# Mixed attention and expert kernel: the first half of the second expert stage's head and routing is done beside the last two batches of the message, and its sends come first in the stage

## The chip, the cores and the metric

The kernel runs on one core of a Trainium2 chip. The number that counts is the device time of one execution in microseconds (us). Names of engines in the profile: PE is TensorE, DVE is VectorE, ACT is ScalarE, POOL is GpSimd, SP is SyncE, which here only issues DMAs; PEld is the loading of weights into PE.

## What is computed

There are 4 batches of 1024 tokens of 128 numbers, all float32. Four layers follow each other, each with a layer norm in front and a residual sum behind:

```python
x = x + attention_a(layernorm(x))      # 16 heads of 8, causal
x = x + ffn(layernorm(x))              # experts, below
x = x + message(layernorm(x))          # 16 channels of rank 64, below
x = x + ffn(layernorm(x))              # the same experts once more

def ffn(x):                            # 8 experts, inner size 512
    h = x + LN(x, ln1) @ attn_w.T
    t = LN(h, ln2)
    logits = t @ gate_w.T              # the best two experts of a token, softmax over the two
    return h + sum(share[e] * down[e](silu(gate[e](t)) * up[e](t)) for the two e)

def message(z):                        # per batch and channel c
    u, v = z @ U[c].T / 32, z @ V[c].T / 32          # 1024 x 64
    q = sigmoid(u @ v.T)                             # 1024 x 1024
    return sum((q @ v) @ U[c] + (q.T @ u) @ V[c] for c) / 32
```

## The kernel before, in words

Every phase writes one program for each engine; engines wait for each other on semaphores. The order of the work on an engine is the order in which its function is written. The phases are the attention, the first expert stage (`moe_phase`, names with `f1`), the message (`message_phase`, names with `m_`) and the second expert stage (the same `moe_phase`, names with `f_` or `f2`). Between phases all engines meet.

**The message** goes through 4 batches of 16 channels, 64 in all. `channels` calls one `body` for each: the first and last two channels of a batch are written out, the twelve between them are a loop. In a channel PE makes the forces (`forces`, L2133), ACT takes their sigmoid (L2265), DVE turns it in 32x32 pieces (L2407) for a DMA to assemble, and PE multiplies both forms with the tokens: `onto_targets` (L2146) and `onto_sources` (L2158), each in pieces that lie between the forces of this channel and of the next. Two banks, `unit[0]` and `unit[1]`, are shared by `factors`, `by_token`, `message` and, in channel 1 of a batch, `turn_message`, which transposes the finished message of the batch before (L2187) so that DVE can add it to x (L2434). POOL only splits weights (`message_weights`).

**An expert stage** has 4096 tokens in 32 tiles of 128, in two halves of 16 tiles; each token has two rows to place. For a half, `head` normalises the tiles (ACT), transposes them and multiplies them by a 128x144 matrix (PE, L1391 and L1406) that holds both attn_w and what the gate needs; DVE adds the product to h, takes moments and gets the logits. `route` picks the best two experts, PE counts rows over tokens (`count`), DVE scans the counts (`f_count`), and gives every row its place (`f_row_of`). ACT writes the normalised rows (`keep_rows`). POOL then **sends** a half's rows by 32 indirect DMAs (L1641: 128 rows each, to `sent_rows` in device memory, sorted by expert). The rows are worked off in 71 **blocks** of 128 rows, each of one expert: SP loads a block (L1304; the first 25 blocks need the sends of half 0 only, all others those of half 1 too), PE transposes it, DVE scales it (`f_t`, L1862), PE does gate and up (L1451 to L1453), the four transposes of the inner product (L1462) and down (L1472), and DVE copies the result (`f_y_rows`). POOL **scatters** it by an indirect DMA (L1647) to `back_rows`, from where it is fetched and summed at the end. Four result buffers rotate (`RING`), so a block waits for the scatter of the fourth before it. POOL's own order before is: plain rows of half 0, 32 sends, 14 sends of half 1 (`LEAD`), and then one scatter and one further send by turns until all are sent, and scatters alone after that.

Of the kernel before, what the change touches and what calls it, by code (L numbers as in the profile page):

```python
# [5 lines left out]
F32 = mybir.dt.float32  # L6
# [8 lines left out]
P = 128  # L15
# [18 lines left out]
GTOK = 4  # L34
# [11 lines left out]
HEAD_COLS = DIM + 2 * EXPERTS  # L46

# [1101 lines left out]
def moe_phase(nc, d, k, name, first_time, out_dram=None):  # L1149
# [11 lines left out]
    LEAD = 14  # L1161
    PAIRS = GTOK // 2
    SUM_PARTS = 2 * GROUPS_ALL
    SUMS_FROM, BACK_AFTER, ADDS_FROM, ADDS_PAIR = 18, HALF_NB + 12, HALF_NB + 7, 3
    ZONES = 3
    with ExitStack() as ctx, ExitStack() as phase:
# [9 lines left out]
        def pair(n):  # L1176
# [7 lines left out]
        norm_all = sb("norm_all", [P, ALL, ROW])  # L1184
# [5 lines left out]
        rest, open_rows, jump = (sb(n, [P, EXPERTS]) for n in ("rest", "open_rows", "jump"))  # L1190
        firsts = sb("firsts", [P, ZONES, EXPERTS])
        half_blocks = sb("half_blocks", [P, 1])
# [5 lines left out]
        best, second, first_at = (sb(n, [P, ALL]) for n in ("best", "second", "first_at"))  # L1198
# [16 lines left out]
        landing = [h[:, :], norm_all[:, :, :].rearrange("p t e -> p (t e)")]  # L1215
# [16 lines left out]
        chosen_ready, counts_full, places_ready, table_ready, x_summed = (  # L1232
            sem(n) for n in ("chosen_ready", "counts_full", "places_ready", "table_ready", "x_summed"))
# [48 lines left out]

        @block.sync
        def _(sp):
# [31 lines left out]
            def bring_back(a):  # L1316
# [5 lines left out]
                for g in range(HALF_GROUPS):  # L1322
                    at = a * HALF_TILES + g * GTOK
                    sp.dma_start(landing[a][:, g * TOP * COLS:(g + 1) * TOP * COLS].rearrange("p (t n e) -> p t n e", n=TOP, e=DIM),
# [47 lines left out]
        def _(pe):  # L1372
# [10 lines left out]
            def head(a):  # L1383

                def turn_group(g):
                    pe.wait_ge(norm_ready, g + 1)
                    if g >= 2:

                        pe.wait_ge(normT_ready, g - 1)
# [6 lines left out]
                for i, g in enumerate(mine):  # L1396
                    if g + 1 in mine:
                        turn_group(g + 1)
                    pe.wait_ge(normT_ready, g + 1)
                    for j in range(PAIRS):  # L1400
                        if g:

                            pe.wait_ge(product_free, PAIRS * (g - 1) + j + 1)
# [8 lines left out]
            def count(a):  # L1412

                pe.wait_ge(chosen_ready, a + 1)
                flat = chosen[:, tiles(a), :].rearrange("p t e -> p (t e)")
                pe.matmul(tally[a][:, 0:FLAT], k["below"][:, :], flat, start=True, stop=True)
                pe.matmul(tally[a][:, FLAT:2 * FLAT], k["ones"][:, :], flat, start=True, stop=True)
                pe.matmul(tally[a][:, 2 * FLAT:2 * FLAT + P], k["ones"][:, :], k["below"][:, :], start=True, stop=True).then_inc(counts_full, 1)

            head(0)  # L1420
# [3 lines left out]
            count(0)  # L1424
# [18 lines left out]
            pe.wait_ge(table_ready, 1)  # L1443
# [64 lines left out]
        def _(act):  # L1508
            def normalise(g):
# [4 lines left out]
                if g >= 2:  # L1514
                    act.wait_ge(turn_full, g - 1)
# [1045 lines left out]
```

## Time and profile before

| what | us |
|---|---|
| median of 3 runs (2993.02 to 2996.45) | 2994.54 |
| the profiled execution | 2993.55 |
| its span in the trace | 2991.4 |
| message, first and last turning on VectorE | 1065.1 to 2640.8 |
| second expert stage, start to end of span | 2666.63 to 2991.4 |

Of the profiled execution 2.15 us lie outside the span. In the views below, a row of a timeline is: start in us from the start of the span, duration of the group, engine, line, operation, what is written and read, how many instructions (x), and in brackets how long the engine had been idle before and what ended that.

### The profile page before, as it was taken

The page shows a single profiled execution, that of the slowest core. Times are in us where ns is not written, and L with a number is a line of the kernel's source. Part 1 is how long each engine was busy: PE and PEld are TensorE (multiplying, and loading weights), DVE is VectorE, ACT ScalarE, POOL GpSimd, SP SyncE. Part 2 cuts the span into 40 slices and gives each one's busy share as a digit, 9 for nine tenths or more (in the row PEclk, how much of TensorE's full clock was granted, in tenths as well). Part 3 has the DMA queues.
Part 4 walks back from the last instruction along what each step waited for, and adds up shares of the span by engine and source line. Part 5 has one row for each costly group of instructions (what it writes and reads, how often), then busy time and mean ns, then how long its engine had stood idle before and what let it go on. Part 6 is the DMA issues. An engine that isn't in the chain of part 4 may idle for free. (4 is left out here: it accounts for less than half of the span.)

```text
span 2991.4 us, 53981 instructions
## 1 busy us (share of the span) xinstructions
PE 2695.8 (90%) x18772; PEld 1700.8 (57%) x18772; DVE 1758.5 (59%) x3407; ACT 1488.6 (50%) x2540; POOL 806.2 (27%) x1052
## 2 busy tenths in 40 slices
PE   5999999996389989999999999999999999962997
PEld 3555555664278845555555555555555555542886
DVE  7777777774447745555555555555555555554576
ACT  2665666666344444554445545454454445533443
POOL 4142423222365311111111111111111111115542
PEclk8999999998599989999999999999999999985998
DMA  5400000002224278889888888888888888871222
GB/s 103 78 15 15 15 15 8 15 15 83 56 93 155 74 165 203 203 205 212 196 200 202 205 205 195 199 204 205 206 195 200 202 205 204 205 231 56 60 76 85
DMA packets 200911, 408.52 MB, mean 137 GB/s; under 512 B 45377, under 2 KB 109002, under 8 KB 195242
## 3 DMA queue, kind: packets, MB, share of 16 engines
q1 hardware_dynamic: 192106, 388.50, 55.4%
q0 software_dynamic: 8640, 17.84, 1.8%
q8 instruction: 101, 1.65, 0.2%
q14 instruction: 64, 0.52, 0.1%
HBM read 38.10 MB, written 39.86 MB: 26 GB/s over the span
## 5 line engine op out<-in xcount | busy, mean ns | idle before, releaser
L2407 DVE STREAM_TRANSPOSE m_turned<-m_sig 128x1024 f32<-128x1024 f32 x512 | 613.4, 1227 | 539.4 <-ACT m_sig L2265 434.5
L2265 ACT ACTIVATE m_sig<-m_f_ps 128x1024 f32<-128x1024 f32 x512 | 496.5, 1022 | 315.1 <-PE m_f_ps L2133 315.1
L2146 PE MATMUL m_v_ps<-m_sig,m_tok 128*64 128x512 f32 x2048 | 497.8, 607 | 0.0
L2158 PE MATMUL m_v_ps<-m_sigT,m_tok 128*64 128x256 f32 x4096 | 466.4, 380 | 13.2 <-DMA m_sigT<-m_turned 13.2
L1023 DVE TENSOR_REDUCE a_maxima<-a_bank 128x1 f32<-128x512 f32 (+4 forms) x624 | 366.7, 641 | 121.3 <-PE a_bank L620 70.1
L2133 PE MATMUL m_f_ps<-m_swap,m_own 64*128 64x512 f32 x1536 | 418.4, 405 | 12.1 <-DMA m_swap<-m_own 9.9
L2158 PEld LDWEIGHTS m_v_ps<-m_sigT,m_tok 128*64 128x64 f32 x4096 | 293.1, 137 | 222.2 <-issue 55.2
L2133 PE MATMUL m_f_ps<-m_own,m_swap 64*128 64x512 f32 x1536 | 418.3, 405 | 0.0
L784 ACT ACTIVATE a_prob<-a_bank 128x512 f32<-128x512 f32 (+1 forms) x608 | 321.3, 585 | 191.9 <-PE a_bank L632 188.4
L2313 POOL TENSOR_TENSOR m_own<-m_uv,m_own 128x1024 fp32r<-128x1024 f32 x64 | 152.0, 2375 | 731.4 <-ACT m_own L2250 731.4
L2133 PEld LDWEIGHTS m_f_ps<-m_swap,m_own 64*128 64x128 f32 x1536 | 270.4, 186 | 108.1 <-issue 48.0
L632 PE MATMUL a_bank<-a_qmT,k_apart 128*128 128x512 f32 (+3 forms) x768 | 262.3, 403 | 18.2 <-DVE a_maxima L1023 9.4
L2133 PEld LDWEIGHTS m_f_ps<-m_own,m_swap 64*128 64x128 f32 x1536 | 270.4, 186 | 1.9
L617 PE MATMUL a_bank<-k_apart,a_qT 128*128 128x512 f32 (+3 forms) x768 | 246.8, 383 | 24.5 <-DVE a_maxima L1023 11.4
L2146 PEld LDWEIGHTS m_v_ps<-m_sig,m_tok 128*64 128x64 f32 x2048 | 124.7, 136 | 239.9 <-issue 239.9
L2277 ACT CAST m_v1T_hi<-m_v_ps 128x256 fp32r<-128x256 f32 x128 | 47.7, 373 | 408.4 <-PE m_v_ps L2158 408.4
L1647 POOL DMA_INDIRECT back_rows<-f_y_rows,f_goes_to x142 | 140.8, 992 | 200.4 <-DVE f_y_rows L1874 194.5
L2416 DVE TENSOR_TENSOR m_v1T_lo<-m_v_ps,m_v1T_hi 128x256 fp32r<-128x256 f32 x128 | 54.3, 424 | 220.2 <-ACT m_v1T_hi L2277 220.2
L632 PEld LDWEIGHTS a_bank<-a_qmT,k_apart 128*128 128x128 f32 x768 | 130.1, 195 | 90.3 <-issue 64.3
L617 PEld LDWEIGHTS a_bank<-k_apart,a_qT 128*128 128x128 f32 x768 | 146.3, 201 | 57.3 <-DVE a_maxima L1023 22.7
L2319 POOL COPY m_fin_w<-uv 128x128 f32 (+1 forms) x64 | 18.6, 291 | 581.4 <-PE m_unit L2175 581.4
L1472 PE MATMUL f_y_ps<-f_w_down,f_innerT 128*128 x1136 | 153.5, 279 | 16.6 <-DVE f_y_rows L1874 9.0
(370 smaller groups left out, 4152.8 us busy)
## 6 DMA issues: line engine op xcount, KB each, us to landing
m_sigT<-m_turned SPq DMA_DIRECT2D x2048, 128.0 KB, 2.5
m_swap<-m_own SPq DMA_DIRECT2D x64, 512.0 KB, 4.4
m_swap<-m_own SPq DMA_DIRECT2D x64, 256.0 KB, 5.1
f_t_rows<-f_sent_rows SPq DMA_DIRECT2D x142, 65.0 KB
f_sent_rows<-clear_rows SPq DMA_DIRECT2D x34, 260.0 KB, 8.7
k_apart<-a_kT SPq DMA_DIRECT2D x64, 128.0 KB, 2.4
f_h<-back_rows SPq DMA_DIRECT2D x8, 512.0 KB, 5.9
back_rows<-f_y_rows,f_goes_to POOLq DMA_INDIRECT x142
```

Source lines behind the costliest of these rows:

```text
L617: mm = pe.matmul(out[:, i, :], qT[g % 2][:, qt * P:(qt + 1) * P], k_apart[g % 2][:, h + i, k0:k1], start=(i == 0 or not masked), stop=not ...
L632: mm = pe.matmul(out[:, i, :], k_apart[g % 2][:, h + i, j * P:(j + 1) * P], qmT[g % 2][:, q0:q1], start=True, stop=True)
L784: act.activation(prob[j % 2][:, h:h + heads, prob_cols(j, q0, q1)], src, ACT.Exp).then_inc(u.free(), 1)
L1023: dve.tensor_reduce(maxima[:, qt, h:h + heads, part], src, AX.X, ALU.max).then_inc(u.free(), 1)
L1472: mm = pe.matmul(y_ps[:, 0:DIM], innerT[p][:, ib * P:(ib + 1) * P], w_down[:, ds(e * INTER + ib * DIM, DIM)], start=(ib == 0), stop=(ib == ...
L1647: pool.indirect_dma_start(back_rows[:, :], bass.IndirectOffsetOnAxis(ap=goes_to[n % UNROLL][:, :], axis=0), y_rows[n % RING][:, :], None). ...
L2133: mm = pe.matmul(f_ps[s][:, cols], tile_of(u[rows, :], j + s * SIDE), v[rows, cols], start=start, stop=stop)
L2146: mm = pe.matmul(v2_ps[h * RANK:(h + 1) * RANK, :], tok[p][:, 0, j + s * SIDE, :], sig[j % 2][s][:, h * HALF:(h + 1) * HALF], start=(j == ...
L2158: mm = pe.matmul(v1_ps[h * RANK:(h + 1) * RANK, g * 2 * P:(g + 1) * 2 * P], tok[p][:, 1, jj, :], sigT[g][:, :, 2 * h:2 * h + 2, jj, :].rea ...
L2265: act.activation(sig[j % 2][s][:, :], f_ps[s][:, :], ACT.Sigmoid).then_inc(sig_ready, 1)
L2313: pool.tensor_tensor(own_lo[p][:, :], uv32[:, :], own_hi[p][:, :].bitcast(F32), ALU.subtract).then_inc(lo_ready, 1)
L2407: dve.transpose(turned[g][:, :, q, :, :], sig[j % 2][s][:, :].rearrange("p (t j a) -> p j t a", j=4, a=STACK)).then_inc(turn_ready, 1)
```

## The change

Three things are changed together.

In the message, the channels of batches 2 and 3 are all written out instead of looped. Between their steps stand the pieces of the second expert stage's first half: in batch 2 moments and scales (channels 2, 3), six head steps of 3, 3, 3, 3, 2 and 2 tiles (channels 4 to 9, with the products one channel later), the second norm's moments and scales (11, 12), and the writing of the rows by ACT, two tiles a channel (from 13 on); in batch 3 the pick of the two experts (channel 0), the counting and scan (1), the places (2) and a table of the experts of the first 25 blocks (3). POOL makes the plain rows and adds them up. The sends themselves are not in the message (`EARLY_SENDS` is 0). `message_weights` on POOL does without its two copies. x of these batches is complete by then: only batches 0 and 1 make the first half.

In the second expert stage (`first_half=1`) head, count and route of half 0 are gone. POOL begins with the 32 sends of half 0, waits for the places of half 1, does 4 of its sends instead of 14, and then two sends after each scatter instead of one. DVE does the late moments and the head of half 1 first, picks its experts and takes its counts, and then does the rest of half 1's routing in pieces between the blocks: the scan after block 0, the blocks of the experts after 1, the places after 2, the table after 4 and 5, the shares after 6.

On POOL (`f_sent_rows` is where rows are sent, `back_rows` where results go), the start of the second expert stage before:

```order
L1629 TENSOR_TENSOR f_h<-x,x_mean 128x512
L1637 TENSOR_TENSOR f_h<-f_h,x_rstd 128x512 x2
L1641 DMA f_sent_rows<-f_norm_all,f_row_of 9088x130 x46
L1647 DMA back_rows<-f_y_rows,f_goes_to 9216x128
L1641 DMA f_sent_rows<-f_norm_all,f_row_of 9088x130
```

and after:

```order
L1674 DMA f_sent_rows<-rows,early_rows 9088x130 x32
L1674 DMA f_sent_rows<-f_rows,f_row_of 9088x130 x4
L1680 DMA back_rows<-f_y_rows,f_goes_to 9216x128
L1674 DMA f_sent_rows<-f_rows,f_row_of 9088x130 x2
L1680 DMA back_rows<-f_y_rows,f_goes_to 9216x128
```

The work on `f_h` is gone, the 32 sends stand first, and each scatter has two sends behind it.

On DVE (`f_chosen` marks the picked experts, `f_t` is a block's scaled rows, `f_goes_to` where a block's results go), from the table of half 1 to the first blocks, before:

```order
L1839 TENSOR_SCALAR f_zone<-f_expert_sum 128x71
L1840 TENSOR_TENSOR f_expert_sum<-f_expert_sum,f_zone 128x71
L1841 TENSOR_SCALAR f_code_of<-f_expert_sum 128x71
L1842 TENSOR_SCALAR f_expert_of<-f_expert_sum 1x71
L1849 TENSOR_TENSOR f_second<-f_second,f_best 128x32
L1852 TENSOR_SCALAR share<-ratio 128x32
L1853 RECIPROCAL share<-share 128x32
L1854 TENSOR_TENSOR ratio<-ratio,share 128x32
L1862 TENSOR_SCALAR f_t<-f_t_turn,ln_cols 128x128
L1864 SCALAR_TENSOR_TENSOR f_goes_to<-f_t_rows,f_code_of 128x1
L1867 TENSOR_TENSOR f_t_lo<-f_t,f_t_hi 128x128
```

and after, from the pick on:

```order
L1805 TENSOR_TENSOR f_chosen<-f_pick,f_other 128x128
L1815 COPY f_kept_tallies<-f_y_ps 128x256
L1936 TENSOR_TENSOR second<-second,best 128x32
L1946 TENSOR_SCALAR f_t<-f_t_turn,ln_cols 128x128
L1949 SCALAR_TENSOR_TENSOR f_goes_to<-f_t_rows,early_code 128x1
L1952 TENSOR_TENSOR f_t_lo<-f_t,f_t_hi 128x128
L1946 TENSOR_SCALAR f_t<-f_t_turn,ln_cols 128x128
L1949 SCALAR_TENSOR_TENSOR f_goes_to<-f_t_rows,early_code 128x1
L1952 TENSOR_TENSOR f_t_lo<-f_t,f_t_hi 128x128
L1999 TENSOR_TENSOR f_inner<-f_silu,f_up 128x512
L1824 COPY f_count<-f_kept_tallies 128x128
L1827 COPY f_count<-f_count 128x8
```

The first blocks stood behind the whole routing; now they stand right behind the pick and the taking of the counts, and the scan (`f_count`) follows the first block's inner product.

On PE in the message (`m_f_ps` forces, `m_v_ps` results of targets and sources, `m_unit` the shared banks, `m_z` here the head's tiles), the middle of a channel before:

```order
L2133 MATMUL m_f_ps<-m_own,m_swap 128x512
L2146 MATMUL m_v_ps<-m_sig,m_tok 64x512 x4
L2158 MATMUL m_v_ps<-m_sigT,m_tok 64x256 x16
L2116 MATMUL m_unit<-ident,m_uv 128x64 x2
L2114 MATMUL m_unit<-ident,m_uv 128x64 x14
L2133 MATMUL m_f_ps<-m_swap,m_own 128x512
```

and after, in batch 2, first the place with the transposes (channel 4 of the batch) and then that with the products (channel 5):

```order
L2312 MATMUL m_f_ps<-m_own,m_swap 128x512
L2325 MATMUL m_v_ps<-m_sig,m_tok 64x512 x4
L2266 MATMUL m_unit<-ident,m_z 128x128 x3
L2337 MATMUL m_v_ps<-m_sigT,m_tok 64x256 x16
L2295 MATMUL m_unit<-ident,m_uv 128x64 x2
L2293 MATMUL m_unit<-ident,m_uv 128x64 x14
```

```order
L2312 MATMUL m_f_ps<-m_own,m_swap 128x512
L2325 MATMUL m_v_ps<-m_sig,m_tok 64x512 x4
L2273 MATMUL m_unit<-head_w,m_z 128x144 x3
L2337 MATMUL m_v_ps<-m_sigT,m_tok 64x256 x16
L2312 MATMUL m_f_ps<-m_swap,m_own 128x512
```

Three transposes stand between the targets and the sources of one channel, three head products between those of the next.

The diff, cut to what the work beside the message and the new order of the second stage are made of:

```diff
-    LEAD = 14
+    LEAD = 4 if first_half else 14
+    SENDS_EACH = 1 + first_half
...
+                if first_half and not b:
+                    pe.wait_ge(counts_taken, 1)
...
+                if first_half and b == FULL_NB:
+                    pe.wait_ge(table_ready, 1)
+                src = k["early_expert"] if first_half and b < FULL_NB else expert_of
+                return pe.value_load(src[0:1, b:b + 1], min_val=0, max_val=EXPERTS - 1)
...
+            if first_half:
+                for j in range(EARLY_SENDS, SENT):
+                    send(0, j)
+            else:
+                plain_half()
+                pool.wait_ge(places_ready, 1)
+                pool.wait_ge(norm_kept, HALF_GROUPS)
+                for j in range(SENT):
+                    send(0, j)
+            pool.wait_ge(places_ready, HALVES - first_half)
...
             for n in range(NB):
                 scatter(n)
-                if LEAD + n < SENT:
-                    send(1, LEAD + n)
+                for j in range(LEAD + SENDS_EACH * n, min(LEAD + SENDS_EACH * (n + 1), SENT)):
+                    send(1, j)
...
+            if first_half:
+                late_moments()
+                late_scales()
...
+                if first_half:
+                    choose(a)
+                    take_counts(a)
+                else:
+                    route(a)
...
+                if first_half and b == 0:
+                    counts = scan(1)
+                if first_half and b == 1:
+                    upto = blocks_of(1, counts)
+                if first_half and b == 2:
+                    placed(1, upto)
+                    rows_placed(1)
+                if first_half and b == 4:
+                    table_sums(1)
+                if first_half and b == 5:
+                    table_codes()
+                if first_half and b == 6:
+                    shares()
...
+    ROUTED = BATCH // HALVES
+    STEPS = ((0, 3), (3, 6), (6, 9), (9, 12), (12, 14), (14, 16))
+    SCALED_AT, STEPS_FROM, SECOND_AT, KEPT_FROM = 2, 4, 11, 13
+    COUNT_AT, SENT_FROM = 1, 3
...
+                if b >= ROUTED:
+                    for c in range(CH):
+                        body(b, c, b * CH + c, c % 2)
+                    continue
...
+            def head_turn(m, i):
+                pe.wait_ge(uv_taken, 2 * m + 1)
+                pe.wait_ge(head_normed, i + 1)
+                for j in range(STEPS[i][1] - STEPS[i][0]):
+                    mm = pe.transpose(unit[0][:, j * P:(j + 1) * P], head_norm[:, j * DIM:(j + 1) * DIM], k["ident"][:, :])
+                mm.then_inc(head_turned, 1)
+            def head_products(n, i):
+                pe.wait_ge(msg_added, 2 * (n - 2) + 2)
+                pe.wait_ge(head_normT_ready, i + 1)
+                for j in range(STEPS[i][1] - STEPS[i][0]):
+                    mm = pe.matmul(unit[1][:, j * HEAD_COLS:(j + 1) * HEAD_COLS], head_normT[:, j * P:(j + 1) * P], k["head_w"][:, :],
+                                   start=True, stop=True)
+                mm.then_inc(head_product, 1)
...
                 forces(n, 0, p)
                 if not first(n):
                     onto_targets(n - 1, 3, 1 - p)
+                    if taken is not None:
+                        head_products(n, taken)
+                    if sent_at(b, c, COUNT_AT):
+                        count(n)
                     onto_sources(n - 1, 0, 1 - p)
                 forces(n, 1, p)
                 onto_targets(n, 0, p)
...
+                    pe.wait_ge(head_taken, 2 * taken + 2)
+                if sent_at(b, c, COUNT_AT):
+                    pe.wait_ge(counts_taken, 1)
...
+                if turned is not None:
+                    head_turn(n + 1, turned)
                 if not first(n):
                     onto_sources(n - 1, 1, 1 - p)
+                if turned is not None:
+                    pe.wait_ge(head_normT_ready, turned + 1)
...
+            def head_rows(i):
+                if i:
+                    act.wait_ge(head_turned, i)
+                act.wait_ge(half_scaled, 1)
+                twice = half_columns(0)[2].start
+                for j, t in enumerate(range(*STEPS[i])):
+                    ins = act.activation(head_norm[:, j * DIM:(j + 1) * DIM], k["x"][:, t * DIM:(t + 1) * DIM], ACT.Identity,
+                                         bias=k["x_away"][:, t:t + 1], scale=k["x_rstd"][:, twice + t:twice + t + 1])
...
+            def head_sums(i):
+                t0, t1 = STEPS[i]
+                own = rows0[:, t0:t1, 0:DIM]
+                product = unit[1][:, 0:(t1 - t0) * HEAD_COLS].rearrange("p (t e) -> p t e", e=HEAD_COLS)
+                dve.wait_ge(head_product, i + 1)
+                dve.wait_ge(plain_done, (t1 - 1) // GTOK + 1)
+                dve.tensor_tensor(own, own, product[:, :, 0:DIM], ALU.add).then_inc(head_taken, 1)
+                dve.tensor_copy(raw_logits[:, t0:t1, :], product[:, :, DIM:]).then_inc(head_taken, 1)
...
+            def head_moments(i):
+                dve.wait_ge(head_taken, 2 * i + 2)
+                for t in range(*STEPS[i]):
+                    ins = dve.bn_stats(flat_stats[:, t * 6:(t + 1) * 6], rows0[:, t, 0:DIM])
+                ins.then_inc(head_stats, 1)
```

## Rows read from the trace of the kernel before

**Rows 1.** The profile's page, its part 2: busy tenths in 40 slices.
```profile
PE   5999999996389989999999999999999999962997
```

**Rows 2.** Windows in the message: us, busy time (instructions) by engine, granted clock.
```profile
core 0: us, PE busy (x) PEld busy (x) DVE busy (x) ACT busy (x) POOL busy (x), PEclk, DMA share, GB/s
2106.00:2130.00 24.00, 24.00 (x180) 13.45 (x178) 12.24 (x15) 12.11 (x17) 4.37 (x5) 1.00 0.89 204
2278.00:2304.00 26.00, 24.90 (x188) 14.39 (x188) 15.46 (x25) 11.30 (x17) 4.38 (x5) 1.00 0.87 198
```

**Rows 3.** One line of the message on VectorE: ns, first and last start.
```profile
L2407 DVE STREAM_TRANSPOSE m_turned<-m_sig x512: 1194/1235/1248, 1065.1 to 2640.8; 128x1024 f32<-128x1024 f32 x171
```

**Rows 4.** Timeline of TensorE, a channel 1: start, us, engine line, idle before.
```profile
2293.62 1.09 PE L2187 MATMUL m_unit<-ident,m_msgT 128*128 128x128 f32 x8
2295.82 0.44 PE L2116 MATMUL m_unit<-ident,m_uv 64*128 64x64 f32 x4 [1.10 <-DVE x L2434]
```

**Rows 5.** Timeline of TensorE, second expert stage: head products, four transposes.
```profile
2678.93 1.22 PE L1406 MATMUL f_up<-head_w,f_silu 128*128 128x144 f32 x8 [0.41 <-DVE f_raw_logits L1702]
...
2771.40 0.60 PE L1462 MATMUL f_out<-ident,f_inner 128*128 128x128 f32 x4
```

**Rows 6.** Timeline of GpSimd, second expert stage: sends (L1641) and scatters (L1647).
```profile
2699.27 1.03 POOL L1641 DMA_INDIRECT f_sent_rows<-f_norm_all,f_row_of  x1 [24.59 <-DVE f_row_of L1824]
...
2738.55 0.96 POOL L1641 DMA_INDIRECT f_sent_rows<-f_norm_all,f_row_of  x1 [0.30 <-issue]
...
2765.89 0.95 POOL L1641 DMA_INDIRECT f_sent_rows<-f_norm_all,f_row_of  x1 [0.30 <-issue]
2770.84 0.96 POOL L1647 DMA_INDIRECT back_rows<-f_y_rows,f_goes_to  x1 [3.99 <-DVE f_y_rows L1874]
...
2828.72 0.96 POOL L1647 DMA_INDIRECT back_rows<-f_y_rows,f_goes_to  x1 [1.55 <-DVE f_y_rows L1874]
...
2972.56 0.96 POOL L1647 DMA_INDIRECT back_rows<-f_y_rows,f_goes_to  x1 [0.73 <-DVE f_y_rows L1874]
```

**Rows 7.** Windows of the scatters alone (L1647): us, GpSimd busy (scatters).
```profile
2770.50:2828.50 58.00, 18.18 (x18) 1.00 0.21 58
2828.50:2972.70 144.20, 51.40 (x53) 1.00 0.23 68
```

**Rows 8.** Timeline of VectorE, routing of half 0, no send under way.
```profile
2686.36 0.29 DVE L1753 TENSOR_REDUCE f_best<-f_logits 128x16 f32<-128x128 f32 x1
...
2689.93 0.29 DVE L1766 TENSOR_TENSOR f_chosen<-f_pick,f_other 128x128 f32<-128x128 f32 x1
2691.96 0.29 DVE L1771 COPY f_count<-f_t_turn 128x128 f32<-128x128 f32 x1 [1.74 <-PE f_t_turn L1418]
...
2693.80 0.17 DVE L1783 CAST f_blocks_int<-f_count 128x8 uint32<-128x8 f32 x1
```

**Rows 9.** Timeline of VectorE, routing of half 1, from among the 32 sends on.
```profile
2719.21 0.28 DVE L1753 TENSOR_REDUCE f_best<-f_logits 128x16 f32<-128x128 f32 x1 [1.11 <-issue]
...
2732.55 0.29 DVE L1766 TENSOR_TENSOR f_chosen<-f_pick,f_other 128x128 f32<-128x128 f32 x1 [1.11 <-DVE f_other L1758]
2735.66 0.29 DVE L1771 COPY f_count<-f_y_ps 128x128 f32<-128x128 f32 x1 [2.81 <-issue]
...
2744.50 0.17 DVE L1781 SCALAR_TENSOR_TENSOR f_blocks_int<-f_open_rows,f_count 128x8 uint32<-128x8 f32 x1 [0.39 <-DVE f_count L1775]
...
2748.99 0.18 DVE L1824 CAST f_row_of<-f_row_of 128x32 uint32<-128x32 f32 x1
```

**Rows 10.** Timeline of the second expert stage: starts of both heads, moments, plain rows.
```profile
2666.63 3.19 ACT L1518 ACTIVATE f_inner<-x,x_away,x_rstd 128x128 f32<-128x128 f32 x8 [6.51 <-PEq L128]
...
2673.38 1.63 DVE L1678 BATCH_NORM_STATS2 stats<-x 128x6 f32<-128x128 f32 x8
...
2692.00 3.17 ACT L1518 ACTIVATE f_inner<-x,x_away,x_rstd 128x128 f32<-128x128 f32 x8
...
2697.28 1.63 ACT L1526 ACTIVATE f_h<-x,f_y_away,x_rstd 128x128 f32<-128x128 f32 x4
```

**Rows 11.** Timeline, end of the 14 sends: first block's product, ScalarE and VectorE.
```profile
2756.94 0.79 PE L1451 MATMUL f_gate<-f_w_hi,f_t_lo 128*128 x1 [0.27 <-issue]
...
2766.85 0.59 ACT L1600 COPY f_innerT<-f_out 128x512 f32<-128x512 f32 x1 [5.05 <-issue]
2768.29 0.41 DVE L1862 TENSOR_SCALAR f_t<-f_t_turn,ln_cols 128x128 f32<-128x128 f32 x1 [5.76 <-remote]
```

**Rows 12.** Timeline of ScalarE beside the 32 sends of the first expert stage.
```profile
773.54 0.59 ACT L1546 CAST f_w_hi<-f_out 128x512 fp32r<-128x512 f32 x1 [19.70 <-remote]
```

More of the change, by code:

```diff
@@ L46 @@
 HEAD_COLS = DIM + 2 * EXPERTS
+ZONES = 3
+EARLY_SENDS = 0
 def scattered_by(blocks, i):
@@ L1423, in _ @@
                     turn_weight(c)
-            count(0)
+            if not first_half:
+                count(0)
             if first_time:
@@ L1817, in route @@
                 link(dve.scalar_tensor_tensor(out=place[:, :, :], in0=beyond[:, :, :], scalar=float(P), in1=place[:, :, :], op0=ALU.mult, op1=ALU.add))
-                for n, one in enumerate((ours, others)):
+                for n, one in enumerate((pick[:, mine, :], other[:, mine, :])):
                     ins = dve.tensor_tensor(places_of[:, n, :, :], one, place[:, :, :], ALU.mult)
@@ new lines, in shares, with route @@
+            def shares():
+                dve.wait_ge(table_ready, 1)
+                dve.wait_ge(ratio_ready, 1)
+                link(dve.tensor_scalar(share[:, :], ratio[:, :], 1.0, None, ALU.add))
+                link(dve.reciprocal(share[:, :], share[:, :]))
+                link(dve.tensor_tensor(ratio[:, :], ratio[:, :], share[:, :], ALU.mult))
+            def route(a):
+                choose(a)
+                dve.wait_ge(counts_full, a + 1)
+                upto = blocks_of(a, scan(a))
+                placed(a, upto)
+                rows_placed(a)
+                if a:
+                    table_sums(a)
+                    table_codes()
+                else:
+                    carry(upto)
@@ L1856, in rows_in @@
+            if not first_half:
+                shares()
             def rows_in(b):
@@ L2289, in body @@
                     high_sources(n - 1, 0)
+                if routed_at(b, c, SCALED_AT + 1):
+                    act.wait_ge(half_var, 1)
+                    half_deviations(act, k, 0).then_inc(half_dev, 1)
+                if turned is not None:
+                    head_rows(turned)
+                if routed_at(b, c, SECOND_AT + 1):
+                    act.wait_ge(second_var, 1)
+                    act.activation(rstd2[:, :], spread2[:, :], ACT.Sqrt).then_inc(second_dev, 1)
+                if isinstance(c, int) and 0 <= (b - ROUTED) * CH + c - KEPT_FROM < EARLY // 2:
+                    keep_rows((b - ROUTED) * CH + c - KEPT_FROM)
                 sigmoids(n, 1)
@@ new lines, in route_second, with take_counts @@
+            def route_second():
+                pick_first(other, second[:, 0:EARLY], first_at[:, :])
+                dve.tensor_tensor(chosen, pick, other, ALU.add).then_inc(chosen_ready, 1)
+            def take_counts():
+                dve.wait_ge(counts_full, 1)
+                for i, to in enumerate((earlier_rows, tile_counts)):
+                    dve.tensor_copy(to, unit[1][:, i * ROUTE:(i + 1) * ROUTE].rearrange("p (t e) -> p t e", e=EXPERTS))
+                dve.tensor_copy(k["numbers"][:, :], unit[1][:, 2 * ROUTE:2 * ROUTE + NB]).then_inc(counts_taken, 1)
+                dve.wait_ge(counts_taken, 1)
@@ new lines, in route_places @@
+            def route_places():
+                dve.scalar_tensor_tensor(out=place, in0=over_tiles(firsts[:, 0, :]), scalar=float(P), in1=place, op0=ALU.mult, op1=ALU.add)
+                link(dve.tensor_tensor(beyond, beyond, over_tiles(jump[:, :]), ALU.mult))
+                link(dve.scalar_tensor_tensor(out=place, in0=beyond, scalar=float(P), in1=place, op0=ALU.mult, op1=ALU.add))
+                for i, one in enumerate((pick, other)):
+                    ins = dve.tensor_tensor(places_of[i], one, place, ALU.mult)
+                link(ins)
+                for i in range(TOP):
+                    ins = dve.tensor_reduce(row_of32[:, i, :], places_of[i], AX.X, ALU.add)
+                link(ins)
+                dve.tensor_copy(k["early_rows"][:, :, :], row_of32[:, :, :]).then_inc(places_ready, 1)
```

446 lines of the change are left out of this document (335 added, 111 removed).

## The prediction

> **What bounds the kernel now.** I read the page first, then windows of the message and of the second expert stage, then the timelines of single engines in that stage. On the page, TensorE is nearly always busy, but for a dip near each expert stage's start and end [rows 1]. The reader is to see two regimes.
>
> In the message PE is the bound without a gap: 24.00 us busy of a channel's 24.00, while DVE and ACT have some 12 and POOL 4.4 [rows 2]. From the first to the last turning it is 1575.7 us [rows 3], 24.6 a channel over 64. Anything that is added to PE there lengthens the message by its full time; what is added to the other engines does so only if PE comes to wait for it.
>
> The second stage starts at s = 2666.63 [rows 10]. It has a preparation in which PE does little: the first send goes off at s+32.6, the last of 32 at s+71.9, the first block's product starts at s+90.3 and the first scatter at s+104.2 [rows 6, 11]. Eighteen blocks follow in 57.88 us, 3.22 each, and then 52 more in 143.84, 2.77 each; the last scatter is at s+305.9, 18.8 us ahead of the span's end [rows 6, 7]. One send takes POOL 39.28 / 31 = 1.27 us from start to start [rows 6].
>
> Beside sends, the other engines are late. With none under way, DVE needs 3.86 us from the first step of the pick to its end, steps of some 0.33; among the 32 sends the same steps take 13.6 us [rows 8, 9]. The scan takes 1.84 against 8.8 [rows 8, 9]. ACT and DVE stand still near the end of the 14 sends and go on at 2766.85 and 2768.29, the first of these at the very end of the last send, 2765.89 + 0.95 [rows 6, 11]. In the first stage ACT stood still for 19.7 us beside such sends [rows 12].
>
> **The message part.** Added to PE are 16 head products, at 1.22 / 4 = 0.31 us each [rows 5], 4.9 us; 16 transposes at 0.60 / 4 = 0.15 [rows 5], 2.4; and three small products for the count, no longer than head products, 0.9 at most. That is 8.2 us, all on the path. Then there are 13 places (six turnings, six products, one count) at which PE waits for ACT or DVE to empty a shared bank. Nothing in the trace shows these waits. The nearest is in channel 1, where PE waits 1.10 us for DVE to add the message to x [rows 4]; that channel takes 26.00 us with 24.90 of it busy [rows 2]. I bound a wait by 0 and 1.10. The new ones have other PE work between request and wait (four pieces of targets, or sixteen of sources) where the old has none, so I take nearer 0, 0.3 each, and 3.9 us in all. DVE and ACT get about 2 us more in a channel of 24 where 12 are idle [rows 2], so I cost their own time at nothing; were that cover gone, each head step would cost about 2 us, 12 in all. POOL gains work but has 19 us idle a channel [rows 2]. Writing out the loops gains or loses nothing that I can see, as PE has no gap in the loop. So the message gets 8.2 + 3.9 = **12 us longer**, between 8 and 22.5.
>
> **The start of the second stage.** Removed are the head and the routing of half 0. The first of 32 sends starts at s instead of s+32.6, and the last is out at s + 32 x 1.27 = s+40.6. The rows must still land and be loaded. No row shows that alone: between the last of the 32 sends and the first product lay 18.4 us with the routing in them [rows 6, 11]. I take 4, as only a lower bound hangs on it: s+45 is the earliest start of a block.
>
> DVE's chain before the first block is now: late moments, 2 x 1.63 us of statistics [rows 10] and about 1.7 of short steps, 5.0; then the head and pick of half 1. For half 0 this took, with no send under way, from 2666.63 to 2690.22, 23.6 us [rows 8, 10]. Half 1 also has its plain rows on ACT, four times 1.63 us [rows 10], half of which I count, so 26.9. Then 1.7 to the count's copy [rows 8]. Unhindered that is 33.6 us.
>
> But the 32 sends now lie beside all of it. In the kernel before, half 1's head started at 2692.00, 7.3 us ahead of the sends, and its pick ended at 2732.84 [rows 6, 9, 10]. The sends then had been under way for 33.6 us, and the chain had got on by 26.9 - 7.3 = 19.6 us: a pace of 0.58. After the change 40.6 us of sends bring the chain 23.7 us on; the other 9.9 follow unhindered, and the first block starts at **s+51**. Bounds: s+45 without any hold-up, s+62 if ACT's standstill of 19.7 us [rows 12] came and the rest went at 0.58 (20.9 x 0.58 = 12.1; 21.5 remain).
>
> The places of half 1 come after three blocks (3 x 3.2) and the scan and the placing, 1.84 and 4.7 us [rows 8, 9]: 16 us more, s+67. Four sends, 5.1 us, and the first scatter can go at **s+72** where it went at s+104.2. The engines are then three or four blocks ahead, and stand, since a result buffer comes free only by a scatter.
>
> **Pace of the first blocks.** A block now has one scatter and two sends, for 14 blocks. POOL alone sets 3 x 1.27 = 3.80 us as the least. A scatter and a send took 3.22 [rows 6] where POOL needs 2.53, half as much again is 4.8, the upper bound. I take 4.3: 60.2 us, s+132. Then 56 intervals at 2.77 are 155, s+287; the blocks by which the engines are ahead bring back between 0 and three intervals (8), and I take one, 3. The last scatter is at **s+284** instead of s+305.9: 22 us. The end behind it is not touched. That ACT's plain work and a second Sqrt now lie in the message costs nothing by the idle time above.
>
> **Sum.** 12 - 22 = -10 us. The profiled execution took 2993.55 us (span 2991.4), so **2983.5**; it lies 1 us under the median of the three runs, 2994.54, so the forecast stands for the median as well: 2983.
>
> **A rule on the sends.** ACT's resumption at the end of the last send [rows 11] says that sends hold up more than DVE. The Trainium skill, page "SBUF — State Buffer", section "Who interferes with whom", has it that only the port pair which DVE and GpSimd share causes contention and that PE and ACT never wait on anyone; by it the chain above would lose next to nothing to sends on ACT and PE. This case's trace does not bear that out: ACT stood 19.7 us beside sends in the first stage [rows 12]. It is a rival below, with its own numbers.
>
> **The rivals.**
>
> Sends do not hold the chain up, since they lie ahead of the blocks: first block at s+45, places s+61, first scatter s+66; pace 3.80, s+119; 155 less 8, s+266. That gains 40, less 12: **2966**. For it: single stretches in the sends go at full pace. Against it: the 13.6 us of the pick. Chance 0.12. (By the rule just named the time would be this one.)
>
> The gain is given back by POOL's order: each scatter stands behind two sends, so blocks wait for buffers. Pace 4.8 for 14 blocks, 67.2, no lead: s+139 and s+294. That gains 12, and the message takes 12: **2994**. For it: POOL's scatters already wait behind sends, 2.53 being POOL's time of 3.22. Against: in most of these intervals it waited for DVE's result [rows 6]. A standstill at the start (s+62) with the pace of 4.3 would cost 11 of the 22 and end at the same time. Chance 0.2.
>
> Slower: PE waits for DVE and ACT in the message. If a bank's emptying stands behind a pair of turnings, about 2 x 1.2 us [rows 3], at each of the 13 places, the message gets 8.2 + 13 x 2.4 = 39 us longer, and with the gain of 22 it is **3011**. For it: DVE is busy in blocks of such pairs, and head sums are queued behind them. Against: DVE idles half of a channel. It decides from 1.06 us a wait on, (22 - 8.2) / 13; over 1.5 it is slower by more than 0.2%. Chance 0.13.
>
> The remaining chance is 0.5 for the forecast (2975 to 2989) and 0.05 for mixtures.
>
> **How the numbers follow.** About 0.2%, 6 us, is what a measurement of this kernel can tell from no change. Faster by more: nearly all of the forecast and the first rival, 0.62. Within it: the second rival and the forecast's edge, 0.17. Slower: the third and some of the second, 0.21. The range reaches from the first rival, 2966, to 3002, between the second and the third. The forecast's own range is 2975 to 2989.
>
> **What would show it.** In the trace after, each channel 4 to 10 of batch 2 should be 1 to 2 us longer, with PE waits under 1 us for DVE or ACT; the first send should stand at the second stage's start, the first `f_t` 51 us later (45 to 62), the first scatter at 72, the fourteenth-next at 132, the last at 284. DVE's pick should again show steps of more than 1 us. The prediction is wrong if PE waits over 1.1 us at the new places, if the chain is held for longer than the sends, or if the blocks after the fourteenth are slower than 2.77, by work on DVE that was ahead of them before.

## The result, and the profile after

The changed kernel is slower: 3015.15 us (median of 9 runs, 3006.07 to 3018.16) against 2995.14 us (median of 10), 20 us more by the medians. The ratio is 1.0062 with a 95% interval of 1.0049 to 1.0074, that is 18.6 us more, where the forecast's sum had 10 less; the time lies outside the range. One run of experiment 8, 3104.45 us, fell into the chip's slower state (granted clock 0.865 for 0.95), and the ratios leave it out. The profiled execution took 3005.82 us, its span is 3004.0; it is one of the two quickest of the changed kernel, so its trace shows the places of the loss, and the runs show its size.

In the message, the turning on VectorE (start of its first and last instruction at the end of the row's numbers) answers to [rows 3]:

```profile
L2681 DVE STREAM_TRANSPOSE m_turned<-m_sig x512: 1195/1236/1250, 1063.2 to 2656.8; 128x1024 f32<-128x1024 f32 x171
```

That is 1593.6 us instead of 1575.7, 18 more; 12 were forecast. The batches that were changed account for more than that: from first turning to first turning batch 2 takes 408.1 us for 395.8, and batch 3, to the last turning, 398.5 for 387.3, 23.5 together. The first two batches came out 5.7 shorter in this execution (787.0 for 792.7; in the other kernels' traces they take 787 to 793). Two kinds of wait of TensorE have grown in batch 3 of the message (us in all, times, longest):

```profile
PE m_v_ps L2337 <- DMA m_sigT<-m_turned: 10.7, 9, 6.5
PE m_unit L2295 <- DVE x L2708: 4.0, 1, 4.0
```

The first is the wait for turned pieces, which stands once in each kernel with 6.5 at the message's end; the rest, 4.2 us in eight waits, lies in channels of batch 3, where TensorE got no new work but the count. The second is channel 1, where it was 1.10 [rows 4]. The head's own work is as forecast; three transposes stand in the 0.48 us between the targets and the sources, three products in 0.94 (timeline of TensorE, two places of batch 2; the next row's start ends each):

```profile
1963.69 0.55 PE L2266 MATMUL m_unit<-ident,m_z 128*128 128x128 f32 x3
1964.17 2.16 PE L2337 MATMUL m_v_ps<-m_sigT,m_tok 128*64 128x256 f32 x18
...
1976.70 1.00 PE L2273 MATMUL m_unit<-head_w,m_z 128*128 128x144 f32 x6
1977.64 2.60 PE L2337 MATMUL m_v_ps<-m_sigT,m_tok 128*64 128x256 f32 x22
```

The second expert stage starts at s = 2683.48. GpSimd's timeline there, with first and last send of half 0, first of half 1, and first, fifteenth and last scatter, answers to [rows 6]:

```profile
2684.08 1.01 POOL L1674 DMA_INDIRECT f_sent_rows<-rows,early_rows  x1 [23.82 <-POOLq L130]
...
2723.26 0.96 POOL L1674 DMA_INDIRECT f_sent_rows<-rows,early_rows  x1 [0.30 <-issue]
2760.02 0.96 POOL L1674 DMA_INDIRECT f_sent_rows<-f_rows,f_row_of  x1 [35.80 <-DVE f_row_of L1882]
...
2765.18 0.96 POOL L1680 DMA_INDIRECT back_rows<-f_y_rows,f_goes_to  x1 [0.30 <-issue]
...
2830.51 0.96 POOL L1680 DMA_INDIRECT back_rows<-f_y_rows,f_goes_to  x1 [2.89 <-DVE f_y_rows L1959]
...
2985.83 0.96 POOL L1680 DMA_INDIRECT back_rows<-f_y_rows,f_goes_to  x1 [0.74 <-DVE f_y_rows L1959]
```

Counted from s, the first scatter is at 81.7 (72 forecast), the fifteenth at 147.0 (132) and the last at 302.4 (284; 305.9 before). The stage gains 3.6 us, not 22. VectorE and ScalarE beside the 32 sends show why (`remote` in a bracket stands where the trace does not name what ended the wait):

```profile
2712.49 0.42 DVE L1740 TENSOR_TENSOR f_h<-f_h,f_up 128x256 f32<-128x256 f32 x1 [15.09 <-remote]
...
2722.23 0.42 DVE L1740 TENSOR_TENSOR f_h<-f_h,f_up 128x256 f32<-128x256 f32 x1 [9.22 <-remote]
...
2737.78 0.28 DVE L1792 TENSOR_REDUCE best<-f_logits 128x16 f32<-128x128 f32 x1
...
2741.34 0.29 DVE L1805 TENSOR_TENSOR f_chosen<-f_pick,f_other 128x128 f32<-128x128 f32 x1
...
2743.52 0.40 DVE L1946 TENSOR_SCALAR f_t<-f_t_turn,ln_cols 128x128 f32<-128x128 f32 x1
```

```profile
2729.26 0.78 ACT L1584 ACTIVATE f_silu<-f_gate,ident,below 128x512 f32<-128x512 f32 x1 [22.96 <-remote]
```

ScalarE stands still for 23 us, to 6 us after the last send's start. What it then takes are the last transposes of the head, and TensorE's records have them long before:

```profile
2698.05 0.60 PE L1406 MATMUL f_gate<-ident,f_inner 128*128 128x128 f32 x4
```

From their end to ScalarE's step are 30.6 us; in experiment 3 below, with no send beside them, the same two steps are 2.9 us apart. So by the trace's records (an end on TensorE is modelled there) the time goes by in the hand-over from TensorE, in no instruction of either engine. What holds the hand-over up no run here shows.

The head is not through when the sends are; its pick then runs at full speed, 3.85 us as in [rows 8], and the first block starts at s+60.0, not s+51. The windows of the scatters answer to [rows 7]: fourteen blocks take 65.3 us, 4.67 each (4.3 forecast), at a granted clock of TensorE of 0.82 of its full speed, and the 56 intervals after them 155.3, 2.77 each, as forecast.

```profile
2765.00:2830.40 65.40, 13.41 (x14) 0.82 0.19 57
2830.40:2986.80 156.40, 55.74 (x57) 1.00 0.22 64
```

### The profile page after: what moved, and what is told of

Its sections match the earlier page's. It is cut to its first block and busy times, and to the rows that moved or that the text cites. A ratio compares the mean times of both kernels' runs of the same rounds, so it can differ in the third digit from the quotient of the medians.

```text
span 3004.0 us, 53036 instructions
## 1 busy us (share of the span) xinstructions
PE 2706.4 (90%) x18770; PEld 1697.5 (57%) x18770; DVE 1754.3 (58%) x3418; ACT 1495.8 (50%) x2546; POOL 805.7 (27%) x1176
## 5 line engine op out<-in xcount | busy, mean ns | idle before, releaser
L2555 POOL TENSOR_TENSOR m_passed<-ones 128x1 f32<-128x1 f32 x64 | 12.3, 193 | 569.3 <-PE m_unit L2354 569.3
```

## The experiments

Each kernel was run on a chip together with the kernel before; ratios are to that. Chips differ by some us (medians of the kernel before: 2991 to 2995).

**1. The channels of batches 2 and 3 written out, nothing else.**

```diff
+                if b >= BATCH // HALVES:
+                    for c in range(CH):
+                        body(b, c, b * CH + c, c % 2)
+                    continue
```

> The kernel before with nothing changed but that the channels of batches 2 and 3 are written out instead of looped (24 channels more than before are written out). Theory W, a written-out channel costs about 0.5 us more than a looped one because the turned pieces reach TensorE later: 24 x 0.5 = 12 us slower than before, about 3007. Rival H, the message is longer only by the head's own work and its waits: no change, 2995 within 3.

Measured: 3007.24 us, ratio 1.0039 (1.0026 to 1.0052): 11.7 us slower. Theory W holds; what the forecast took for nothing is a little over half of the message's cost. In the trace TensorE, with the same 5604 products from the first turning of batch 2 to that of the last channel of batch 3, waits longer for turned pieces (us in all, times, longest; the kernel before, then this one):

```profile
PE m_v_ps L2158 <- DMA m_sigT<-m_turned: 1.6, 4, 0.5
```

```profile
PE m_v_ps L2162 <- DMA m_sigT<-m_turned: 13.2, 21, 1.0
```

**2. The changed message, the second stage as before.**

```diff
-        moe_phase(nc, d, k, "f2", False, out, first_half=1)
+        moe_phase(nc, d, k, "f2", False, out)
```

> The changed message, followed by the second expert stage as it was before, which does the first half's head and routing again (so its numbers differ: x already holds the first half's sums). Both W and H: the whole cost of the message is here and no gain, so it is slower than the changed kernel by what the new stage gains: 3.5 us by the changed kernel's trace, about 3018; 22 by the forecast, about 3037.

Measured: 3016.98, ratio 1.0074 (1.0061 to 1.0087): 22 us slower than before. The changed stage therefore gains the difference to 1.0062, 3.6 us, as the trace above says; the intervals of the two overlap, so it is the trace that carries the point.

**3. The sends of half 0 in the message.**

```diff
-EARLY_SENDS = 0
+EARLY_SENDS = 32
-    COUNT_AT, SENT_FROM = 1, 3
+    COUNT_AT, SENT_FROM = 1, 4
...
+                if b == ROUTED + 1 and c >= SENT_FROM:
+                    for j in range(3 * (c - SENT_FROM), min(3 * (c - SENT_FROM) + 3, EARLY_SENDS)):
+                        send(j)
```

> The changed kernel with the 32 sends of the first half put into batch 3 of the message, three a channel from channel 4 on. Theory S, the sends hold up the head of half 1: with none beside it the first scaled rows stand at s+34 to s+36 instead of s+60, the first scatter at s+56, the last at about s+277 instead of s+302, a gain of 25 over the changed kernel less what the sends cost the message (0 to 17 us, the second if they hold its engines as they held the head before): 2990 to 3007. Rival, the weights that are loaded at the stage's start hold the head up: the first scaled rows stay at s+55 to s+60, 3015 or slower.

Measured: 2988.61, ratio 0.9979 (0.9971 to 0.9988), 6 us faster than before and some 25 faster than the changed kernel. That is a little under the range expected: the places in the stage each came 3 to 5 us earlier than theory S had them. The stage (s = 2696.30) in its trace, first scaled rows, first send of half 1, first, fifteenth and last scatter:

```profile
2727.70 0.41 DVE L1946 TENSOR_SCALAR f_t<-f_t_turn,ln_cols 128x128 f32<-128x128 f32 x1
```

```profile
2744.22 1.01 POOL L1674 DMA_INDIRECT f_sent_rows<-f_rows,f_row_of  x1 [71.93 <-DVE f_row_of L1882]
...
2749.39 1.52 POOL L1680 DMA_INDIRECT back_rows<-f_y_rows,f_goes_to  x1 [0.30 <-issue]
...
2813.73 0.96 POOL L1680 DMA_INDIRECT back_rows<-f_y_rows,f_goes_to  x1 [0.30 <-issue]
...
2968.35 0.96 POOL L1680 DMA_INDIRECT back_rows<-f_y_rows,f_goes_to  x1 [0.73 <-DVE f_y_rows L1959]
```

With no send beside it, the head is through at s+31.4 (33.6 was the forecast's unhindered sum) and the last scatter stands at s+272.1, 30 us ahead of the changed kernel's. In the message 32 sends, three a channel, cost about 5 us by these two traces: batch 3 to the stage's start is 430.1 us for 425.1 in the changed kernel.

**4. Channels 6 to 13 of batch 3 looped again.**

```diff
-                if b >= ROUTED:
+                if b == ROUTED:
...
-                for c in range(2):
-                    body(b, c, b * CH + c, c)
-                with eng.Fori(1, CH // 2 - 1) as cc:
+                from_c = 6 if b > ROUTED else 2
+                for c in range(from_c):
+                    body(b, c, b * CH + c, c % 2)
+                with eng.Fori(from_c // 2, CH // 2 - 1) as cc:
```

> The changed kernel with channels 6 to 13 of batch 3, where nothing was added, looped again. Theory W: 8 x 0.5 = 4 us faster than the changed kernel, about 3011, and looped channels of 24.3 in the trace. Rival H: no change, 3015, channels of 24.9 whether looped or not.

Measured: 3011.26, ratio 1.0058 (1.0046 to 1.0070). The time is as W has it, but its interval holds the changed kernel's ratio too, so the trace has to carry the point. Four channels, 8 to 11, from first turning to first turning, take 97.2 us when looped (24.29 each; first fence), and 99.8 when written out (24.95; second fence, the changed kernel). All of batch 3 takes 394.7 us for 398.5.

```profile
2468.72 1.25 DVE L2680 STREAM_TRANSPOSE m_turned<-m_sig 128x1024 f32<-128x1024 f32 x1 [1.63 <-DMA m_sigT<-m_turned]
...
2565.88 1.25 DVE L2680 STREAM_TRANSPOSE m_turned<-m_sig 128x1024 f32<-128x1024 f32 x1 [1.38 <-ACT m_sig L2460]
```

```profile
2463.00 1.25 DVE L2681 STREAM_TRANSPOSE m_turned<-m_sig 128x1024 f32<-128x1024 f32 x1 [1.82 <-DMA m_sigT<-m_turned]
...
2562.78 1.25 DVE L2681 STREAM_TRANSPOSE m_turned<-m_sig 128x1024 f32<-128x1024 f32 x1 [2.25 <-DMA m_sigT<-m_turned]
```

**5 to 7. Which engine's code?** The loops of one engine can be kept or written out alone, as the order of work is the same (below, the edit of the third, on the kernel before).

```diff
-        def channels(eng, body):
+        def channels(eng, body, written_from=BATCH):
...
+                if b >= written_from:
+                    for c in range(CH):
+                        body(b, c, b * CH + c, c % 2)
+                    continue
...
-            channels(pe, body)
+            channels(pe, body, BATCH // HALVES)
```

> As the kernel with the sends in the message, but SyncE, whose part of the message has nothing added to it, keeps its loops over channels 2 to 13 in batches 2 and 3. Theory SP: what a written-out channel costs comes from SyncE's queue, which issues 34 DMAs a channel and is busy for 22 of its 24.3 us: 24 x 0.5 = 12 us faster than with the sends in the message alone, about 2977, and channels after batch 3's fifth near 24.4. Rival PE, TensorE's own longer code costs the time: no change, about 2989.

Measured: 2987.39, ratio 0.9982 (0.9969 to 0.9996), the same as with SyncE written out too (0.9979, experiment 3, on which this run is built).

> The kernel before with the channels of batches 2 and 3 written out on SyncE alone. Theory SP: as slow as with all engines written out, about 3007. Rival PE: no change, about 2995.

Measured: 2993.96, ratio 1.0001 (0.9992 to 1.0010), no change. Theory SP falls twice.

> The kernel before with the channels of batches 2 and 3 written out on TensorE alone. Theory SP: no change, about 2995. Rival PE: about 3007. If neither this nor the run with SyncE alone is slower, the cost lies with VectorE, ScalarE or GpSimd.

Measured: 3004.46, ratio 1.0034 (1.0022 to 1.0046), 10 us slower: TensorE's code alone makes nearly all of the 11.7. What it waits for is a turned piece, and VectorE waits for such a piece at the same time (timelines of TensorE and VectorE in this run):

```profile
2482.30 0.87 PE L2162 MATMUL m_v_ps<-m_sigT,m_tok 128*64 128x256 f32 x6 [0.74 <-DMA m_sigT<-m_turned]
2482.39 1.25 DVE L2411 STREAM_TRANSPOSE m_turned<-m_sig 128x1024 f32<-128x1024 f32 x1 [2.75 <-DMA m_sigT<-m_turned]
```

The DMA queues from 1850 to 2660 us (packets, MB, share) show 18 fetches of instructions on queue 8 before, and 47 in this run, 16 KB each, so 29 more (the expectation of experiment 8 has 35):

```profile
q8 instruction: 18, 0.29, 0.1%
```

```profile
q8 instruction: 47, 0.77, 0.4%
```

Of the turned pieces, those that had such a fetch beside them landed 2.42 us after the end of their issue, 156 of them, and the 886 others 1.97 (means, 1850 to 2660 us); the mean of all is 2.04, as in the kernel before. This suggested that the fetches, not a want of code, delay the message, as transfers.

**8. Extra transfers without the code.** The kernel before with its loops, and an extra copy of two pieces of 16 KB by ScalarE's DMA queue in 26 channels; before each, ScalarE waits until the last one has landed (cut):

```diff
+                    act.dma_start(k["sent_rows", "f1"][0:64, :].rearrange("(o a) b -> o (a b)", o=2)[:, 0:4096],
+                                  d["gate_proj"][0, 0:64, :].rearrange("(o a) b -> o (a b)", o=2)[:, 0:4096]).then_inc(extra_in, 16)
```

> The kernel before, loops as they were, with two pieces of 16 KB copied within device memory by a DMA of ScalarE's queue in 26 channels of batches 2 and 3 (52 pieces; the longer code of TensorE brought 35 fetches of 16 KB). Theory, the fetches delay turned pieces as transfers of their size: 26 channels at 0.3 to 0.6 us, 8 to 15 us slower than before. Rival, TensorE itself stands still for want of code: no change, 2995.

Measured: 2998.37, ratio 1.0015 (1.0006 to 1.0024): 4.5 us slower, under the range of the theory, but not the rival's nothing. TensorE's waits in this run (1856 to 2660 us) are again those for turned pieces, 19 of them and none over 1.3 us:

```profile
PE m_v_ps L2159 <- DMA m_sigT<-m_turned: 8.5, 19, 1.3
```

So extra transfers beside the message's own do delay it. They are not quite like the fetches: the trace shows the copies as 104 packets of 8 KB, four a channel, and a fetch as one of 16 KB.

```profile
q10 hardware_dynamic: 104, 0.85, 0.4%
```

The same stretch as in experiment 1 in three traces, the kernel before, experiment 7 and this one (length, TensorE's busy time and products, and then the other engines):

```profile
1857.80:2622.70 764.90, 760.25 (x5604) 424.86 (x5604) 401.17 (x494) 376.91 (x530) 135.59 (x155) 1.00 0.88 202
```

```profile
1855.60:2631.40 775.80, 763.87 (x5604) 423.08 (x5605) 400.68 (x494) 377.52 (x531) 135.72 (x155) 1.00 0.87 200
```

```profile
1855.90:2630.80 774.90, 764.01 (x5606) 424.12 (x5604) 400.73 (x493) 377.33 (x531) 135.65 (x155) 1.00 0.87 201
```

Here the transfers alone lengthen the stretch by 10.0 us and the written-out code by 10.9. TensorE's idle time grows by 6.2 and 7.3 us, most of it waits for turned pieces (1.6 before, 7.3 and 6.4), and its busy time by some 3.7 in both. So these traces show hardly any idle time of TensorE that comes with the longer code and not with the transfers alone. But the profiled execution of this run is one of its slower ones (3001.61), and by the run times the copies cost 4.5 us and the code 10. That transfers are the whole of the 10 us is not shown; the packets' size, when in a channel they come, or time that TensorE loses itself may make the difference. This stays open.

**9. One send behind each scatter again**, on top of the sends in the message.

```diff
-    LEAD = 4 if first_half else 14
-    SENDS_EACH = 1 + first_half
+    LEAD = 14
+    SENDS_EACH = 1
```

> As the kernel with the sends in the message, but with 14 sends of half 1 ahead of the blocks and one behind each scatter, as before the change. Theory, two sends behind each scatter set the pace of the first blocks: first scatter 12.7 us later, 18 blocks at 3.2 instead of 14 at 4.6 and 4 at 2.6, that is 57.9 for 74.8, so 4 us faster in all, about 2985. Rival, the pace is set by the engines that run beside the sends: the first scatter comes 12.7 us later and nothing comes back, about 3001.

Measured: 2985.76, ratio 0.9971 (0.9958 to 0.9983); 2 us better than experiment 3 by the ratios, within both intervals. In the trace the first and the nineteenth scatter are 58.8 us apart, 3.27 a block, and the last comes at s+269.4 for s+272.1. The theory holds by the trace; as a time it is not separated. The granted clock does not set the pace: these blocks ran at 0.85, those of the kernel before at 1.00 with 3.22 each [rows 7].

**10. The count one channel later**, in the changed kernel.

```diff
-    COUNT_AT, SENT_FROM = 1, 3
+    COUNT_AT, SENT_FROM = 2, 4
```

> The changed kernel with the count, its scan and all that follows one channel later in batch 3 (from channel 2 instead of 1), so that VectorE adds the message to x first. If the wait of 4.0 us in channel 1 comes from the scan that stands ahead of that sum: channel 1 back from 31.9 to about 27, 3 to 4 us faster than the changed kernel, about 3011. If it comes from the count itself, it moves to channel 2 and the time stays, 3015.

Measured: 3005.32, ratio 1.0044 (1.0031 to 1.0057), 5 us better than the changed kernel by the ratios, whose intervals just overlap. In the trace channel 1 takes 26.1 us for 31.9, as expected, and TensorE's wait for x in batch 3 is back at what it was:

```profile
PE m_unit L2295 <- DVE x L2708: 1.1, 1, 1.1
```

In the changed kernel the scan and the blocks stood ahead of that sum on VectorE (its timeline in channel 1, from the scan's first step to the sum): 

```profile
2300.69 0.28 DVE L2783 TENSOR_TENSOR m_z<-m_z 128x120 f32<-128x120 f32 x1
...
2303.33 0.17 DVE L2797 TENSOR_SCALAR m_parts<-m_rest 128x8 f32<-128x8 f32 x1
2303.54 1.28 DVE L2708 TENSOR_TENSOR x<-x,m_unit 128x512 f32<-128x512 f32 x2
```

**11. Are the weights to blame for the hold-up?** They were loaded beside the 32 sends.

```diff
             if not first_time:
+                sp.wait_ge(sent[0], 16 * SENT)
                 for i, w in enumerate(prepared):
```

> The changed kernel, but the experts' weights, which were loaded from the start of the second stage beside the 32 sends, are loaded only when these have landed. If the sends alone hold up the head of half 1, its pick ends as late as in the changed kernel, s+57 to s+59, with ScalarE again idle for some 20 us; if the weights beside them make the hold-up worse than the forecast's pace of 0.58, the pick ends at about s+49. The whole time is not the question: the first block must wait for the weights, some 20 us.

Measured: 3024.03 (2 runs), ratio 1.0105 (1.0075 to 1.0134). The pick ends at 2751.47, s+57.8 with s = 2693.65, as in the changed kernel (s+58.1), and ScalarE stands still nearly as long, with the DMA engines 0.16 busy from 2704 to 2730 us (0.54 in the changed kernel):

```profile
2732.89 0.78 ACT L1585 ACTIVATE f_silu<-f_gate,ident,below 128x512 f32<-128x512 f32 x1 [21.62 <-remote]
```

So the weights are not to blame. With experiment 3, where the weights were loaded and no send was under way, it is the sends that hold the head up.

**12. What the experiments point to**: experiment 9 with TensorE's channels 4 to 13 of batch 3 and all of SyncE's looped, and the count in channel 2.

```diff
-    COUNT_AT, SENT_FROM = 1, 4
+    COUNT_AT, SENT_FROM = 2, 5
...
+                from_c = 4 if b > ROUTED else 2
...
-            channels(sp, body)
+            channels(sp, body, (ROUTED, ROUTED + 1))
...
-            channels(pe, body)
+            channels(pe, body, (ROUTED + 1,))
```

> As the kernel with one send behind each scatter, and TensorE's channels 4 to 13 of batch 3 looped again, the count moved from channel 1 to channel 2 of that batch, SyncE looped. If TensorE's written-out channels cost 10.2 / 24 = 0.42 us each and the count's place costs 2.9 us (TensorE's wait for x grew from 1.1 to 4.0): 2985.8 - 4.2 - 2.9 = about 2979. If neither holds, 2986.

Measured: 2973.03, ratio 0.9930 (0.9918 to 0.9943): 21 us faster than the kernel before, and some 39 than the changed one. Both edits together gave more than the 7 us that were summed for them; with experiment 9 on another chip, the ratios are 12 us apart. Where the other 5 come from is not shown.

## Why the prediction was wrong

**Message, "Writing out the loops gains or loses nothing that I can see."** This is the step that failed first: it was costed at nothing and measured 11.7 us (experiment 1). The reason given, no gap of TensorE in the loop, speaks against a gain and not against a loss. TensorE's busy row [rows 2] hid that the turned pieces came with little to spare: for the same products it waited 1.6 us for them when looped and 13.2 when written out.

**Message, the head's work.** 8.2 us were summed. In the trace the six places of transposes take 2.6 us and those of products 5.1, from start to start as above, and the count 0.9: 8.6 in all. Right.

**Message, 13 waits at 0.3 us.** Those of the head did not come. The products stand right ahead of the place where TensorE waits for turned pieces, and fill part of that wait: channels 4 to 10 of batch 2 take 25.70 us each with the head's work and 25.01 when only written out (experiment 1's trace), 4.8 us more for 7.8 us of work; in batch 2 TensorE waits 2.3 us for turned pieces, and 6.7 in experiment 1. The wait that did come was not among the 13: channel 1 went from 1.1 to 4.0, as the scan was put ahead of the sum on VectorE. "I cost their own time at nothing" failed there; in its trace experiment 10 gives it back. So of the message's 22 us, 11.7 are the longer code, and by the traces 4.8 the head's work and 2.9 this wait; 2 to 3 are not placed.

**Stage, "the first block starts at s+51".** It was s+60. This step failed too; it makes 9 of the 18 us by which the stage's gain fell short. The pace of 0.58 came from sends of which a head already had 7.3 us behind it; the same sends beside the whole of a head, where TensorE, ScalarE and VectorE hand groups to each other, let ScalarE stand still for 23 us, and the chain took 60.0 us for 31.4 without them. That case was in the working, as the bound of s+62 from [rows 12], and was the nearer row: in the first stage too the sends began with a head (at 738.02 us, the head at 737.20). The rule that TensorE and ScalarE wait for nobody (the Trainium skill, page "SBUF — State Buffer", section "Who interferes with whom") would give the chain its unhindered 33.6 us; the traces agree with that only where no send is beside it, 31.4 us in experiment 3, and not in the changed kernel or in experiment 11, where ScalarE idles 22.96 and 21.62 us.

**Stage, pace.** 4.67 for 4.3, 5 us in all; the bound of 4.8 was nearer. **The lead** of one interval, 3 us, did not come back: the four intervals after the fourteenth block take 2.56 each, and all 56 are 2.77 in the mean. The places, 16 us after the first block, and the four sends were right.

**Sum.** Forecast 12 - 22; measured 22 - 3.6 (experiment 2 and the changed kernel). No rival had it: the third had the message dear, by waits that did not come; the second had the stage's gain cut to about half, by the slow pace or by a standstill at the start, and not by both. The range ended at 3002 since each of these was priced with the others at their middle.

## What to carry to other kernels

Before loops are written out to make room for other work, the price of the longer code is to be measured by itself, engine by engine; here a run with TensorE's loops alone written out cost 10 us, and one with SyncE's nothing. A bound engine without a gap is no sign that its feed has time to spare. A burst of indirect DMAs from GpSimd was not only GpSimd's time: beside a chain of short hand-overs between engines it cost 29 us, in small portions beside the message about 5. Work that is moved onto idle time of an engine is not free if it stands ahead of what the bound engine waits for.

## What the runs showed of the hardware that was not expected

Twenty-nine more fetches of 16 KB, with all others 0.4% of the DMA engines' time, came with 10 us of 800 when TensorE's code was written out; copies of 32 KB in each of 26 channels, without that code, cost 4.5. Thirty-two sends in a row held ScalarE still for 19.7, 23.0 and 21.6 us, whether or not the experts' weights were loaded beside them, and in the changed kernel ScalarE took transposes of TensorE 30.6 us after their end in the trace, for 2.9 us with no send beside them. The same sends at three a channel in the message cost some 5 us in all.
